# Gate products and token counts two chunks later in a layer's loop, and idle products between two layers

### Which function is being tuned?

```python
def _rgcn_layer(x, W, self_w, b, src, dst, edge_type, num_nodes):
    xW = jnp.einsum('ni,rio->rno', x, W)
    msg = xW[edge_type, src]
    agg = jax.ops.segment_sum(msg, dst, num_segments=num_nodes)
    return agg + x @ self_w + b

h = relu(_rgcn_layer(layernorm(x), W1, ...)); x = x + _rgcn_layer(h, W2, ...)

# experts, on layernorm(x)
logits = x @ gate_w + gate_b
idx = jnp.argmax(softmax(logits), axis=-1)
one_hot = jax.nn.one_hot(idx, E)
pos = (jnp.cumsum(one_hot, axis=0) * one_hot).sum(-1) - 1
kept = pos < C
buf = zeros((E, C, D)).at[idx, min(pos, C)].set(x, mode='drop')
hmid = relu(einsum('ecd,edf->ecf', buf, w1) + b1)
ybuf = einsum('ecf,efd->ecd', hmid, w2) + b2
x = x + ybuf[idx, min(pos, C - 1)] * (prb * kept)
```

### Which lines change?

In the second layer the gate product of a block is issued three chunks after the block's turning instead of one, and the count of tokens three chunks after the step that makes the picks instead of one. Behind the last weight product of the first layer, TensorE gets 16 products of the identity with ones, whose result nobody reads.

```diff
--- before.py
+++ after.py
@@ -130,7 +130,7 @@
 
 NORM_STEPS, CHOICE_STEPS = 6, 10
 PICK_STEP, COUNT_STEP = 4, 6
-WHILE_CHOOSING, WHILE_LOADING, WHILE_STARTING = 14, 32, 12
+WHILE_CHOOSING, WHILE_LOADING, WHILE_STARTING, BETWEEN_LAYERS = 14, 32, 12, 16
 
 
 def routing_chunk(j, step):
@@ -1036,10 +1036,10 @@
                     for k in range(NK - 2) if l == 1 else ():
                         if c == gated_after(k):
                             turn_x(k)
-                        if c == gated_after(k) + 1:
+                        if c == gated_after(k) + 3:
                             gate(k)
                     for j in EARLY_BATCHES if l == 1 else ():
-                        if c == routing_chunk(j, NORM_STEPS + PICK_STEP) + 1:
+                        if c == routing_chunk(j, NORM_STEPS + PICK_STEP) + 3:
                             tokens_before(j)
                 for w in range(W_STEPS):
                     weight_step(S, l, NK - 1, w)
@@ -1050,6 +1050,8 @@
                 if l == 1:
                     route(LATE_BATCH)
                     keep_busy(WHILE_LOADING)
+                else:
+                    keep_busy(BETWEEN_LAYERS)
 
                 passes = passes_of(pe)
                 with pe.If(passes > 1):
```

### What did one profiled run look like?

One profiled execution on the slowest core, in us unless ns is written; L12 is line 12 of the kernel. 1 busy time (PEld: TensorE's weight loads), 2 busy tenths in 40 slices (PEclk: granted clock), 3 DMA queues, 4 the chain that ended last, 5 costly groups with the idle time before them and its releaser, 6 DMA issues.

```text
span 1005.0 us, 23712 instructions
## 1 busy us (share of the span) xinstructions
PE 884.9 (88%) x5360; PEld 773.2 (77%) x5360; DVE 593.6 (59%) x1762; ACT 229.3 (23%) x343; POOL 640.4 (64%) x684
## 2 busy tenths in 40 slices
PE   1499897998998999699898799899999897999996
PEld 1388785886766868577787679788887787999995
DVE  5856454454544544244565656557655633789997
ACT  5311111111111111101121101113112113566562
POOL 6577777777777777277777777777777761022133
PEclk9999899899999999879999979999999998999999
DMA  6734645445347444133434444444444332654641
GB/s 194 236 114 116 193 120 158 151 120 147 115 120 229 117 141 124 49 110 114 146 112 130 134 114 147 121 116 116 121 115 118 108 143 82 182 167 134 190 136 29
DMA packets 75582, 133.88 MB, mean 133 GB/s; under 512 B 19166, under 2 KB 50940, under 8 KB 75434
## 3 DMA queue, kind: packets, MB, share of 16 engines
q0 software_dynamic: 32320, 84.73, 29.1%
q1 hardware_dynamic: 35086, 40.89, 13.0%
q10 hardware_dynamic: 8027, 6.66, 2.2%
HBM read 113.10 MB, written 22.60 MB: 135 GB/s over the span
## 4 chain that ended last, share of the span: by engine, by line
PE 45%; POOL 19%; issue 12%; DMA 10%; DVE 7%; ACTq 4%; DVEq 2%; ACT 1%; SPq 0%; POOLq 0%
POOL ring L534 19%; PE bank L899 15%; PE bank L933 13%; DMA ring<-table,src_rows 8%; PE bank L1083 4%; PE bank L1084 4%; PE bank L1085 4%; ACTq L733 2%; PE bank L920 2%; DVE accum L1328 1%; ACTq L730 1%; DMA rows<-in_x 1%; PE bank L1092 1%; PE bank L922 1%; PE bank L1107 1%
## 5 line engine op out<-in xcount | busy, mean ns | idle before, releaser
L534 POOL DMA_INDIRECT ring<-table,src_rows x598 | 569.1, 952 | 207.9 <-issue 182.8
L899 PEld LDWEIGHTS bank<-hot,ring 128*128 128x128 f32 x2432 | 351.0, 198 | 128.4 <-DMA ring<-table,src_rows 90.0
L1328 DVE TENSOR_TENSOR accum<-bank,accum 128x224 f32 x626 | 245.1, 392 | 340.8 <-PE bank L899 321.3
L899 PE MATMUL bank<-hot,ring 128*128 128x112 f32 x2432 | 386.4, 288 | 58.6 <-DMA ring<-table,src_rows 45.0
L933 PE MATMUL bank<-weights,accum 128*128 128x256 f32 x1280 | 381.3, 395 | 1.5 <-DVE accum L1328 1.5
L933 PEld LDWEIGHTS bank<-weights,accum 128*128 128x128 f32 x1280 | 208.6, 197 | 7.8 <-DVE accum L1328 1.9
L1324 DVE TENSOR_SCALAR hot<-key_iota,key 128x112 f32<-128x112 f32 x626 | 183.9, 296 | 0.0
L587 POOL DMA_INDIRECT out<-y_out,slot_info x32 | 35.5, 1108 | 134.1 <-DVE y_out L1533 127.4
L669 ACT ACTIVATE turned_rows<-bank 128x256 f32<-128x256 f32 x40 | 15.4, 384 | 389.3 <-PE bank L911 339.5
L687 ACT ACTIVATE accum<-empty_rows 128x2048 f32<-128x2048 f32 x37 | 70.8, 1913 | 89.4 <-PE bank L933 50.5
L1083 PE MATMUL bank<-slot_hi,w_hi 128*128 128x392 f32 x128 | 44.4, 347 | 1.2 <-DVE slot_lo L1539 1.2
(11 more groups left out here) (189 smaller groups left out, 723.7 us busy)
## 6 DMA issues: line engine op xcount, KB each, us to landing
until_experts<-table SPq DMA_DIRECT2D x1280, 1.0 KB
until_experts<-table ACTq DMA_DIRECT2D x1024, 1.0 KB
w_raw<-in_L_ffn_w SPq DMA_DIRECT2D x16, 1024.0 KB, 5.9
ring<-table,src_rows POOLq DMA_INDIRECT x598
dispatched<-empty_rows SPq DMA_DIRECT2D x16, 393.5 KB
weights<-in_L_gnn_W SPq DMA_DIRECT2D x4, 1024.0 KB, 6.1
slot_rows<-dispatched SPq DMA_DIRECT2D x8, 392.0 KB
slot_res<-dispatched SPq DMA_DIRECT2D x8, 392.0 KB
```

The costliest lines, as they stand in the source:

```text
L534: pool.indirect_dma_start(ring[:, q, :], None, table[l] if at is None else at, bass.IndirectOffsetOnAxis(ap=src_rows[:, c:c + 1], axis=0), ...
L899: last = nc.tensor.matmul(chunk_sum[c % SUMS][:, h, :], rows_in[:, h * 128:(h + 1) * 128], hot[:, c % HOTS, :], start=True, stop=True)
L1328: return V.tensor_tensor(at, chunk_sum[u % SUMS].rearrange("c h (r n) -> c h r n", r=R), at, ALU.add)
```

### How fast was the old version?

| | |
|---|---|
| time, median of 3 runs | 1010.18 us (1009.45 to 1010.27) |
| profiled execution: its time, its span | 1006.76 us, 1005.0 us |
| TensorE busy | 884.9 us, 88% |
| GpSimd busy | 640.4 us, 64% |
| VectorE busy | 593.6 us, 59% |
| TensorE idle before the gate products (line 953), until ScalarE's copy | 6.7 us in 9 places |
| TensorE idle before a token count (line 961), until the picks | 5.1 us in 4 places |
| granted TensorE clock over the span | 0.964 of full |

### Did it help?

The kernel now needs 0.65% less time.

The changed kernel takes 1002.78 us (1001.27 to 1005.78, four executions) against 1010.22 us (1009.45 to 1010.43, four). The ratio is 0.9935 with a 95% interval of 0.9914 to 0.9955: faster by 0.65%, some 6.6 us, with 4.5 to 8.7 us in the interval.

What follows compares the result with a forecast made beforehand. The prediction took GpSimd's unbroken gathers to set the second layer's pace, with TensorE late for good only behind 779. Its terms, 1.7 + 1.2 = 2.9 us of gain, gave 1007.3 us, range 1005.0 to 1010.3.

Steps and rivals of the forecast that it cites:

- the waits for the turned blocks: Second layer, TensorE: 5.5 us in seven places between 540 and 780, claimed off the path, replaced by waits for rows.
- The gathers set the pace: Second layer: GpSimd issues row gathers without a break, one each 1.25 us, and no wait for TensorE slows them.
- the last early count: Second layer behind 779: this token count waits 1.69 us for the picks; three chunks behind they are there, gaining 1.7 us.
- the clock dip behind it: Right after that stretch: clock 0.57 for 4 us costs 1.7 us; its loss, at seven chances in ten, counted 1.2.
- the 16 idle products: Between the layers: about 3.9 us, fit into TensorE's 7.0 us idle; may keep the clock up, but worth 0.
- a new dip falls behind 797 us: Way to slower: a 4 us dip behind 797 adds 1.7 us and loses the gain, some 1012.3 us; slower 0.07.

### Why was the prediction wrong?

The forecast was 1007.3 us, within 1005.0 to 1010.3, and the change gave 1002.78. The direction and the main mechanism were right; one term was called zero that is not, and one was taken for less than it is. These two account for 4.7 us in the traces, where the forecast had 2.9; the rest of the 6.6 us measured is not located.

The main cause of the gain is the token count of the third batch, near the end of the second layer. TensorE used to wait 1.69 us there for VectorE's picks, and 2.4 us later its clock was 0.57 for four microseconds. It happens where TensorE is behind the gathers for good, so every microsecond reaches the end. With this one count alone moved the kernel took 1004.12 us, 0.9961 of before (0.9946 to 0.9976), some 3.9 of the 6.6 us, and with all counts moved the time from the last gather to the last block's weight products fell from 11.0 to 7.7 us.

Point by point:

- That the waits for the turned blocks are not on the path: right. With the gate products alone moved these waits went from 6.1 to 0.6 us and the time stayed (0.9994, 0.9977 to 1.0010); TensorE waited for rows and for VectorE instead. The gathers set the pace: 381.1 us from the first to the last before, 381.4 after.
- That the last early count gives 1.7 us, and the clock dip behind it another 1.7, taken at seven chances in ten, 1.2, so 2.9 in all: the mechanism was right, and this term was sized too low. The stretch at the layer's end became shorter by 3.3 us, nearly the full 1.7 + 1.7. The dip lies in front of 797 us in each of the four profiled kernels that keep the wait for the picks, and in none of the four that have this count later (1.00 throughout). Times their stretches, the clocks below 1.00 make 1.7 us lost in three of the four (0.57 over 4 us, twice; 0.69 over 2.4 and 0.76 over 4) and 3.4 us in the fourth (0.84 over 4.6, 0.50 over 2.4 and 0.63 over 4), so the dip can also cost twice what was put in. The Trainium skill says under "TensorE: Matmul & The Clock Gate", section "HAM oscillation — how this bites in real kernels", that waits for DMA between groups of matmuls let the clock fall so that the next group starts cold; the traces agree in that a stretch with only 2.43 of 4.6 us busy had a clock of 0.57 behind it, but the products right behind the wait did not start cold: they ran at 1.00 for 2.4 us first.
- That the 16 idle products are worth 0: this step failed. It asked only whether they fit into the 7.0 us of TensorE's idle time and whether a warmer clock would pay, and both answers hold: they fit, and the gathers set the pace whatever the clock. It did not ask when the first gather starts. The idle products also stand in front of something that TensorE does next, a register load and a branch. With them alone the first gather starts 3.0 us after the first layer's last product, where the five profiled kernels with neither them nor another delay have 4.2 to 5.1 us (4.4 before); the time was 0.9976 of before (0.9962 to 0.9990), some 2.4 us less. A kernel with no idle products, in which TensorE only waits for the table before it loads and branches, has the same 3.0 us and 0.9982 (0.9968 to 0.9996). Since the gathers run without a break afterwards, the last one starts earlier by as much. In the profiled execution with the plain wait the longer clock dip at the layer's end took this back; over twelve executions the gain is there.
- The range: its lower bound, 5.2 us of gain, left no room for a term outside the sum. The traces show 3.3 us at the end and 1.4 at the beginning, 4.7 us, of the 6.6 measured. 4.7 lies within the measured 4.5 to 8.7 but would by itself still give 1005.5 us, inside the range; the other 1.9 us, which took the time below it, were located in no trace. The parts measured by time alone do add up: 4.1 us (2.3 to 6.0) with gates and counts moved and 2.4 us (1.0 to 3.8) with the idle products alone. So it may be that single traces show too little of what varies between executions, the length of the dip above all, but this is not shown. The time to the last product of layer one, where the change does nothing, differed by 2.7 us between the two profiled executions, and executions of the kernel before spread from 1006.61 to 1012.74 us, so four executions cannot fix the size closer.
- That the kernel gets slower if a new dip falls behind 797 us, at some 1012.3 us (its own terms, 1010.2 + 1.7, make 1011.9): the dip did not come; from 797 to 809 us the clock is 1.00 in all eight profiled kernels.

How TensorE's load and branch reach GpSimd's first gather can be followed in the traces up to one step. The gather waits for the first layer's last write to the table, 144 packets. Where TensorE is not held back, an instruction packet of 0.02 MB comes 0.5 to 1.1 us after the issue of that write, 135 packets of the write have landed at 1.4 us, and the other nine land late, the last of them between 2.5 and 3.4 us. Where TensorE is held back, by idle products or by a plain wait, the instruction packet comes at 2.8 us or later and all 144 packets have landed at 1.4 us. In all eight kernels the first gather starts some 1.1 to 1.3 us after the write's last packet. Nine of 144 is one part in 16, and the core has 16 DMA engines; that the instruction packet sat in front of one engine's share of the write (over 0.3 us it took 27.4% of 16 engines, which makes an estimated 1.3 us of one) fits all this, but the view lists no single engine. Nor does it name whose instructions the packet carries; it came later in just the three kernels that hold TensorE's branch back. The Trainium skill says under "Runtime: NRT & Kernel Launch", section "Instruction fetch mechanics", that a taken branch can force a page of instructions to be fetched by DMA; the traces are in keeping with that, by the instruction packet at 2.8 us or later instead of 0.5 to 1.1, but no run here shows the fetch to be TensorE's.

### What carries over to other kernels?

Where a producer never pauses, find the last place at which the consumer is level with it: a wait before that place is worth nothing, a wait behind it all of itself, and the clock dip that follows it comes on top. Put a product that needs another engine's result a few steps behind that result, not one. And when filler work changes a time, test it against a plain wait at the same place: it may help by what it postpones. Where a transfer lands late, look at what else its DMA engines were given, also for instructions.

### What did the runs show of the hardware?

- A gap in TensorE's work of 1.69 us, in a stretch that was busy for 2.43 of 4.6 us, was followed first by 2.4 us at full clock and then by a granted clock of 0.57 over 4 us, one of the two levels being half (1.2 GHz) and the other full (2.4 GHz). Without the gap it stayed at 1.00, in four kernels.
- 16 idle products right behind full work did not keep the clock up in the thin stretch that followed: TensorE was busy for 1.35 of 4 us, at 0.85, and then got 0.50 for 4 us.
- What TensorE does after its last product (a register load and a branch) lengthened the time from that product to GpSimd's first gather from 3.0 us to between 4.2 and 5.1 us in five kernels; with the branch held back it was 3.0 us in three kernels out of three. In those five, nine of the 144 packets of the write that the gather waits for landed up to 3.4 us after its issue and behind an instruction packet; in those three all had landed at 1.4 us.
